# Two causal attention stages: the order of TensorE's work, paired exponentials, packed maxima

## The diff under test

- TensorE's order is a list made in advance by a small model of the engines (`order_of_products`): at each step the next of three queues (maxima, scores for a pair of heads, values of a step) whose inputs the model has ready first is taken, maxima first where they tie.
- Scores for exponentials are made and exponentiated for two heads at a time: 96 exponentials of a layer instead of 192, from two buffers of 2 x 512 instead of three of 512. The mask goes over pairs as well.
- Maxima are reduced from three buffers of 512 columns. Of each chunk's last 512 keys, narrow blocks of several heads share a buffer and a reduction (4 heads of 128, 2 of 256); the first 512 keys of chunk 1 are reduced apart, and `split_max` takes the larger of the two. A layer has 152 reductions instead of 128.
- `probs` has 12 buffers (three steps) instead of 8 (two).

The products, their columns and their types stay the same.

```diff
+STEPS = [(p, kt) for p, (_, qc) in enumerate(PHASES) for kt in range((qc + 1) * TILES)]
+FIRST_STEP = [STEPS.index((p, 0)) for p in range(len(PHASES))]
+PAIR = 2
+PAIRS = len(STEPS) * GH // PAIR
...
+def maxima_of(p):
+    work = []
+    for t in range(TILES):
+        if PHASES[p][1] == 1:
+            work += [(p, t, j, 1, 0, CH) for j in range(GH)]
+        width = (t + 1) * P
+        heads = CH // width
+        work += [(p, t, j, heads, PHASES[p][1] * CH, width) for j in range(0, GH, heads)]
+    return work
...
+ROW_LAG, MAX_BANKS, SCORE_PAIRS, PROBS = 2, 3, 2, 12
+BEHIND = PROBS // GH
...
+def order_of_products():
+    signal, place, split, late = 0.1, 3.2, 1.15, 1.0e9
+    now = vector = scalar = pool = 0.0
+    free, split_at, placed, exp_at, ready, summed, copied, stood = {}, {}, {}, {}, {}, {}, {}, {}
+    pair = item = step = done = 0
+    rows, order = [], []
+    def advance():
+        nonlocal scalar, pool, done
+        while True:
+            s = done // (GH // PAIR)
+            if rows and rows[0][0] <= done:
+                _, p, i, at = rows.pop(0)
+                scalar = max(scalar, at) + 0.25
+                free[i], placed[p] = scalar + signal, scalar + signal + place
+            elif done in stood and (s < BEHIND or s - BEHIND in summed):
+                p = STEPS[s][0]
+                if p > 0 and s == FIRST_STEP[p] + 1 and done % (GH // PAIR) == 1 and p - 1 not in copied:
+                    scalar = copied[p - 1] = max(scalar, summed[FIRST_STEP[p] - 1]) + 0.6
+                scalar = max(scalar, stood[done], summed[s - BEHIND] if s >= BEHIND else 0) + 0.17 + 0.86e-3 * PAIR * queries_of(s)[1]
+                exp_at[done] = ready[done] = scalar + signal
+                if queries_of(s)[2]:
+                    pool = max(pool, scalar + signal) + 0.41
+                    ready[done] = pool + signal
+                done += 1
+            else:
+                return
+    while pair < PAIRS or item < len(ITEMS) or step < len(STEPS):
+        advance()
+        starts = {}
+        if item < len(ITEMS):
+            starts["max"] = free.get(item - MAX_BANKS, 0 if item < MAX_BANKS else late)
+            if ITEMS[item][0] == "rows":
+                starts["max"] = max(starts["max"], split_at.get(ITEMS[item][1], late))
+        if pair < PAIRS:
+            s = pair // (GH // PAIR)
+            p = STEPS[s][0]
+            starts["scores"] = exp_at.get(pair - SCORE_PAIRS, 0 if pair < SCORE_PAIRS else late)
+            if pair == FIRST_STEP[p] * GH // PAIR:
+                starts["scores"] = max(starts["scores"], placed.get(p, late))
+            if s - step > BEHIND:
+                starts["scores"] = late
+        if step < len(STEPS) and (step + 1) * GH // PAIR <= pair:
+            p = STEPS[step][0]
+            starts["values"] = max(ready.get(step * GH // PAIR + i, late) for i in range(GH // PAIR))
+            if p > 0 and step == FIRST_STEP[p]:
+                starts["values"] = max(starts["values"], copied.get(p - 1, late))
+        kind = min(starts, key=lambda k: max(starts[k], now))
+        assert starts[kind] < late
+        now = max(now, starts[kind])
+        slow = 2 if now < 22 else 1
+        if kind == "scores":
+            now += slow * PAIR * (0.01 + 0.43e-3 * queries_of(pair // (GH // PAIR))[1])
+            stood[pair] = now + 0.22
+            order.append((kind, pair))
+            pair += 1
+        elif kind == "values":
+            now += slow * (0.2 + 1.67e-3 * queries_of(step)[1])
+            summed[step] = now + 0.22 + signal
+            order.append((kind, step))
+            step += 1
+        else:
+            what, n = ITEMS[item]
+            if what == "max":
+                p, t, j, heads, lo, width = MAXIMA[n]
+                now += slow * (0.44e-3 * heads * width + (0.065 * heads if lo == PHASES[p][1] * CH else 0.005))
+                vector = max(vector, now + 0.22) + 0.15 + 1.05e-3 * heads * width
+                free[item] = vector + signal
+                if n + 1 == MAXIMA_UP_TO[p]:
+                    vector += split
+                    split_at[p] = vector + signal
+            else:
+                now += slow * 0.17
+                rows.append((pair, n, item, now + 0.22))
+            order.append(("item", item))
+            item += 1
+    return order
+ORDER = order_of_products()
...
-    NP, TB = 8, 3
...
-        probs = sb("probs", [P, NP, CH])
-        mx = sb("mx", [P, 2, GH, TILES])
+        probs = sb("probs", [P, PROBS, CH])
+        mx = sb("mx", [P, 2, NC, GH, TILES])
         nm, rest = (sb(n, [P, GH, TILES]) for n in ("nm", "rest"))
         mst = sb("mst", [P, 2, GH, MP, TILES], BF16)
-        rows = sb("rows", [MP * PER_PHASE, 2, P], BF16)
-        ps_s = pb("ps_s", [P, 2, N])
-        ps_e = pb("ps_e", [P, TB, CH])
+        rows = sb("rows", [COLS, 2, P], BF16)
+        ps_s = pb("ps_s", [P, MAX_BANKS, CH])
+        ps_e = pb("ps_e", [P, SCORE_PAIRS, PAIR, CH])
...
+            def max_scores(i, n):
+                p, t, j, heads, lo, width = MAXIMA[n]
+                g, qc = PHASES[p]
+                if qc == 0 and (n == 0 or MAXIMA[n - 1][0] < p):
                     pe.wait_ge(m.stacked, (g + 1) * STACK_SIGNALS)
                 free(i)
-                keys, qt = keys_of(n), qc * TILES + t
-                q = qs[0:STK, g, j, qt * P:qt * P + P]
-                for lo in range(0, keys, CH):
-                    hi = min(lo + CH, keys)
-                    pe.matmul(ps_s[:, i % 2, lo:hi], q, ks[0:STK, g, j, lo:hi], start=True, stop=(hi < keys))
-                pe.matmul(ps_s[:, i % 2, keys - P:keys], m.above[:], m.identb[:], start=False, stop=True)\
-                  .then_inc(s_full, 1)
+                qt, last = qc * TILES + t, lo == qc * CH
+                for h in range(heads):
+                    a = h * width
+                    ins = pe.matmul(ps_s[:, i % MAX_BANKS, a:a + width], qs[0:STK, g, j + h, qt * P:qt * P + P],
+                                    ks[0:STK, g, j + h, lo:lo + width], start=True, stop=not last)
+                    if last:
+                        ins = pe.matmul(ps_s[:, i % MAX_BANKS, a + width - P:a + width], m.above[:], m.identb[:],
+                                        start=False, stop=True)
+                ins.then_inc(s_full, 1)
...
+            def scores(v):
+                s = v // HALF
+                p, kt = STEPS[s]
+                g = PHASES[p][0]
+                if v == FIRST_STEP[p] * HALF:
+                    pe.wait_ge(*rows_place(p))
+                if v >= SCORE_PAIRS:
+                    pe.wait_ge(exp_done, v - SCORE_PAIRS + 1)
+                lo, n, _ = queries_of(s)
+                for i in range(PAIR):
+                    j = v % HALF * PAIR + i
+                    ins = pe.matmul(ps_e[:, v % SCORE_PAIRS, i, 0:n], ks[0:ROWS, g, j, kt * P:kt * P + P],
+                                    qs[0:ROWS, g, j, lo:lo + n], start=True, stop=True)
+                ins.then_inc(st_full, 1)
...
-            for i in ITEMS_FIRST:
-                item(i)
             pe.wait_ge(m.stacked_ones, 16)
-            for u in range(UNITS):
-                scores(u)
-                for i in ITEMS_AFTER[u]:
-                    item(i)
-                if u % GH == GH - 1 and u >= GH:
-                    values(u // GH - 1)
-            values(GROUPS * NST - 1)
+            for kind, n in ORDER:
+                if kind == "scores":
+                    scores(n)
+                elif kind == "values":
+                    values(n)
+                elif ITEMS[n][0] == "max":
+                    max_scores(n, ITEMS[n][1])
+                else:
+                    max_rows(n, ITEMS[n][1])
...
-            for p in ROWS_FIRST:
-                rows_out(p)
-            for u in range(UNITS):
-                g, n = u // NEXP, queries_of(u)[1]
-                act.wait_ge(st_full, u + 1)
-                if u % GH == 0 and u // GH >= 2:
-                    act.wait_ge(pv_done, u // GH - 1)
-                act.activation(probs[:, u % NP, 0:n], ps_e[:, u % TB, 0:n], ACT.Exp, scale=HD ** -0.5).then_inc(exp_done, 1)
-                for p in ROWS_AFTER[u]:
-                    rows_out(p)
-                if u % NEXP == GH + 1 and g > 0:
-                    copy_out(g - 1, 1)
-                if u % NEXP == (TILES + 1) * GH + 1:
-                    copy_out(g, 0)
-            copy_out(GROUPS - 1, 1)
+            for v in range(PAIRS):
+                for p in range(len(PHASES)):
+                    if ROWS_BEFORE[p] == v:
+                        rows_out(p)
+                s = v // HALF
+                n = queries_of(s)[1]
+                if STEPS[s][0] > 0 and v == (FIRST_STEP[STEPS[s][0]] + 1) * HALF + 1:
+                    copy_out(STEPS[s][0] - 1)
+                act.wait_ge(st_full, v + 1)
+                if v % HALF == 0 and s >= BEHIND:
+                    act.wait_ge(pv_done, s - BEHIND + 1)
```

(126 more changed lines are left out.)

## The program it belongs to

```python
scores = jnp.einsum('bhqd,bhkd->bhqk', qn, kn) / jnp.sqrt(jnp.asarray(hd, x.dtype))
causal = jnp.tril(jnp.ones((C, C), bool))
scores = jnp.where(causal, scores, jnp.finfo(scores.dtype).min)
w = jax.nn.softmax(scores, axis=-1)
a = jnp.einsum('bhqk,bhkd->bhqd', w, v)
```

## Where the time went without the edit

| | |
|---|---|
| time, median of 3 | 1035.24 us |
| profiled execution, its time | 1029.49 us |
| profiled execution, its span | 1027.7 us |
| TensorE busy in the span | 824.6 us (80%) |
| VectorE busy | 630.9 us (61%) |
| ScalarE busy | 413.9 us (40%) |
| reductions to row maxima, layer 0 / layer 1 | 128 x 754 ns / 128 x 754 ns |
| exponentials, layer 0 / layer 1 | 192 x 493 ns / 192 x 492 ns |
| products for the exponentials, layer 0 / layer 1 | 58.3 / 58.7 us busy |

### Its profile

The page is one execution under the profiler, slowest core; times in us unless marked ns, Lnnn a source line. Parts: engine busy times, 40 slices in busy tenths (PEclk is TensorE's granted clock), DMA queues, the critical chain, the costliest instruction groups (busy, mean ns, idle before and its releaser), DMA issues. The chain is left out here.

```text
span 1027.7 us, 12729 instructions
## 1 busy us (share of the span) xinstructions
PE 824.6 (80%) x4306; PEld 515.1 (50%) x4306; DVE 630.9 (61%) x1272; ACT 413.9 (40%) x852; POOL 196.2 (19%) x352
## 2 busy tenths in 40 slices
PE   2526898898669976899888699766999999838797
PEld 1422333322558853333323579655556666536676
DVE  6787777650865477777742678745327674256575
ACT  4032366667432151466665454244112222124453
POOL 1533111322010021121231000010502222200053
PEclk9856699989879986799988899876999999969899
DMA  7107210000000056300000600089311111030001
GB/s 238 41 9 241 68 57 2 2 2 1 1 1 1 1 175 209 100 26 1 2 1 1 119 1 1 1 285 377 114 47 33 51 42 42 26 129 1 1 1 41
DMA packets 49524, 63.97 MB, mean 62 GB/s; under 512 B 12502, under 2 KB 34774, under 8 KB 49462
## 3 DMA queue, kind: packets, MB, share of 16 engines
q1 hardware_dynamic: 47590, 58.05, 18.3%
q0 software_dynamic: 1872, 5.13, 1.4%
HBM read 50.30 MB, written 15.51 MB: 64 GB/s over the span
## 5 line engine op out<-in xcount | busy, mean ns | idle before, releaser
L731 DVE TENSOR_REDUCE at0mx<-at0ps_s 128x1 f32<-128x128 f32 (+7 forms) x128 | 92.4, 754 | 36.7 <-PE at0ps_s L633 35.9
L731 DVE TENSOR_REDUCE at1mx<-at1ps_s 128x1 f32<-128x128 f32 (+7 forms) x128 | 92.3, 754 | 35.2 <-PE at1ps_s L633 34.1
L707 ACT ACTIVATE at0probs<-at0ps_e 128x512 f32<-128x512 f32 (+3 forms) x192 | 85.0, 493 | 52.7 <-PE at0ps_e L657 51.6
L707 ACT ACTIVATE at1probs<-at1ps_e 128x512 f32<-128x512 f32 (+3 forms) x192 | 84.8, 492 | 53.2 <-PE at1ps_e L657 52.1
L990 PE MATMUL f2ps<-gu_raw,f2xT_b 128*128 x184 | 82.9, 593 | 1.0 <-ACT f2xT_b L1065 1.0
L1083 ACT ACTIVATE f2sg<-f2ps 128x512 f32<-128x512 f32 x31 | 18.5, 598 | 134.1 <-PE f2ps L990 100.9
L632 PE MATMUL at0ps_s<-ks,qs 96*128 96x512 bf16 (+3 forms) x192 | 59.6, 371 | 10.8 <-DVE at0mx L731 6.1
L632 PE MATMUL at1ps_s<-ks,qs 96*128 96x512 bf16 (+3 forms) x192 | 58.9, 368 | 11.6 <-DVE at1mx L731 6.0
L657 PE MATMUL at1ps_e<-qs,ks 99*128 99x512 bf16 (+3 forms) x192 | 58.7, 356 | 3.8 <-ACT at1probs L707 2.1
L657 PE MATMUL at0ps_e<-qs,ks 99*128 99x512 bf16 (+3 forms) x192 | 58.3, 350 | 4.0 <-ACT at0probs L707 2.1
L720 POOL TENSOR_SCALAR_AFFINE_SELECT at1probs<-at1probs 128x128 f32<-128x128 f32 x128 | 36.6, 292 | 127.9 <-ACT at1probs L707 125.9
(11 more groups left out here) (391 smaller groups left out, 1823.1 us busy)
## 6 DMA issues: line engine op xcount, KB each, us to landing
gu_raw<-in_L_ffn_w_gate_up SPq DMA_DIRECT2D x8, 1024.0 KB, 12.7
scratch<-parts SPq DMA_DIRECT2D x8, 768.0 KB, 3.9
qs<-scratch SPq DMA_DIRECT2D x48, 128.0 KB, 2.7
ks<-scratch SPq DMA_DIRECT2D x48, 128.0 KB, 2.8
dn_raw<-in_L_ffn_w_down SPq DMA_DIRECT2D x8, 512.0 KB, 12.1
f2x_in<-slots_in SPq DMA_DIRECT2D x23, 129.0 KB, 2.1
slots_in<-in_c_empty SPq DMA_DIRECT2D x1, 2944.0 KB, 17.2
traw<-in_L_ffn_w_gate_up SPq DMA_DIRECT2D x1, 2048.0 KB, 11.9
```

The costliest lines, as they stand in the source:

```text
L707: act.activation(probs[:, u % NP, 0:n], ps_e[:, u % TB, 0:n], ACT.Exp, scale=HD ** -0.5).then_inc(exp_done, 1)
L731: dve.tensor_reduce(mx[:, p % 2, j, t:t + 1], ps_s[:, i % 2, 0:keys_of(n)], AX.X, ALU.max).then_inc(s_red, 1)
```

## A guess before measuring

TensorE was taken to bound both attention stages; about 8 us of waits and 2 us at the end saved, less 2 us of new waits, net 8 us a layer, 16 us in two: 1019 us, between 1002 and 1033 us.

## Measured

Faster: a run takes 5.0% less time than it did.

The change brought the time from 1035.1 us to 982.58 us, the median of 4 runs from 981.41 to 987.29. The ratio is 0.9502, with a 95% interval from 0.9471 to 0.9533: 52.5 us less, where 16 us had been forecast.

The account below looks back on a forecast made before the run.

Parts of the forecast that it names:

- TensorE bounds the middle, so its work stays and only its listed waits can go: Middle of the attention stages: TensorE busy 18.71 of 20 us; about 8 of 11.7 us of waits go in a layer.
- VectorE has slack, and 24 more reductions cost nothing on the path: Attention stages: the 24 further reductions of a layer fall on VectorE, busy 15.13 of 20 us, and cost nothing.
- The 2.0 us wait for the first split at the start stays: Start of the attention stage: TensorE's 2.0 us wait for the first split is not removed by the change.
- The end gives 2 us, from the third step and cheaper pairs: End of the stage, 225 to 245 us: three steps kept and pairs at 0.93 instead of 1.11 us save 2 us.
- 2 us of new waits for the pairs' buffers: Attention stage: a whole pair of scores must wait for a pair of buffers, 2 us set against the gain.
- The way to a slower time: Attention stages: model durations miss the chip's, the list holds products back, 5 us more a layer, 1045 us; slower: chance 0.13.

## Afterwards

### Why the prediction was right or wrong

The forecast was 1019 us, 16 us less than before; the kernel took 982.58 us, 52.5 us less. The direction was right, the size was not. The main cause of the gain is that VectorE's reductions to row maxima, which stood and waited in turn with TensorE, now follow one another: in layer 0 their busy time stayed at 92.4 and 90.7 us while the idle time before them fell from 36.7 to 17.4 us, of 25.1 us that the stage lost. Two parts of the change do that together. With TensorE's order alone put back to the old rule the kernel took 1006.0 us, and with the packing of narrow blocks alone taken out 1006.9 us, each about half of the way back to 1035.

**TensorE bounds the middle, so its work stays and only its listed waits can go.** This is the step that failed. The prediction took TensorE's 18.71 busy us of 20 (165 to 185 us of the span, at the full clock) for a full engine, and the rows of its waits for VectorE (11.7 us in a layer, of which 8 would go) for all that could be won in the middle. The waits that were counted did go, 10.8 us of the 11.7. But the stage of layer 0 lost 25.1 us: TensorE's idle time fell by 12.1 us, and its busy time by 13.0 us (141.46 to 128.51) for the same 904 products. By an estimate from the shortest spacing of the products in the traces, the products in that stretch of 20 us needed 17.1 us, not 18.71. In the whole stage TensorE stood 38.5 us before and 20.7 after, which is 18 of the 25 us; the other 7, at most, are products that ran at the lower clock before. The Trainium skill, in "Trainium Kernel Development and Optimization", section Best Practices, says to judge how far TensorE is from its limit by the arithmetic done and by the weight loads' busy share, and not by how busy its products look. This trace agrees: before the change the products' row was busy 87% of the stage, their own time at the granted clock fills 76% by the estimate, and the weight loads were busy 31%.

**VectorE has slack, and 24 more reductions cost nothing on the path.** Right for these 24 by luck, for a reason that was not given, and wrong as a reading. VectorE's 152 reductions took 1.7 us less than the 128: one over four heads of 128 columns takes 0.69 us, where four single ones took 0.28 us each. But VectorE had little room to spare. 15.13 us busy of 20 was the share of an engine that waits in turn, and the last phase's scores cannot start before its last maxima. Without the packing VectorE had 4.3 us more work in a layer, and the kernel was 24.3 us slower: the maxima of a phase came so late that TensorE stood 7.1 us at the transfer of their rows, against 1.6 us, with the clock down behind the longest of these waits. Whether that work set it off, or the emptier buffers that come with it, stays open.

**The 2.0 us wait for the first split at the start stays.** This was a misreading: the wait stood at the other end of the stage, before the transpose of the last phase's maxima at 225.42 us, behind VectorE's last reduction. It went with the new order: the kernel after shows no such wait behind its last reduction, and with the old order put back alone the transposes waited for a split eight times, 8.5 us together. The start, which the sum left as it was, lost 3.4 us in layer 0, from 16.5 to 13.1 us up to the first product for an exponential. With three buffers for maxima it took 13.1 us also when the old order was put back or the packing taken out, and with the new order and two buffers 16.3 us.

**The end gives 2 us, from the third step and cheaper pairs.** The term had the right parts and too small a size: from the last reduction's start to the last copy's, layer 0 went from 29.1 to 23.9 us. With only two steps kept the end took 29.6 us again, and the kernel 997.1 us. So the third step is worth 14.5 us, but only behind the new maxima: added to the order alone, with single exponentials and wide maxima, it gave nothing (1008.6 against 1007.4 us). The saving for a pair was met: 1.02 us for two heads of 512, where two single ones had taken 1.20 us (0.93 and 1.11 had been reckoned, from a median that lies under the 0.60 us of a single one of 512). The pairs were worth 4.3 us in all.

**2 us of new waits for the pairs' buffers.** They did not come: scores waited 1.8 us for exponentials, 2.1 us before.

**The clock was left out of the sum.** The mean granted clock of the two stages rose from 0.87 and 0.86 to 0.93 and 0.94. By the same estimate, products at the lower level cost at most 33.4 us in the two stages before and 16.3 after, so at most 17 of the 50 us are the clock. How much of this comes of the shorter waits is open: filling TensorE's lull ahead of the stage did not lift the clock, and no run changed the clock alone. The Trainium skill says, in "TensorE: Matmul & The Clock Gate", Part 1, that the clock is set by how busy TensorE has been recently. The traces fit that in one direction: without packing the clock was at 0.74 behind the 3.8 us wait, where the kernel after, without that wait, had 1.00.

**The way to a slower time**, a model that misses the chip's durations so that the list holds products back, did not happen: the products' waits for VectorE fell to 0.9 us.

### What to carry to other kernels

Where two engines hand buffers to one another, look at the idle time of both: if each waits for the other in turn, neither busy share shows the limit. Price TensorE's products by the shortest spacing of their starts and compare the sum with the stretch; here 107 us of products stood in a stage of 162. A static order is worth as much as the chain behind it lets it be. Taken out one at a time, the order, the packing, the third step and the pairs cost 23.5, 24.3, 14.5 and 4.3 us, more together than the 52.5 us of the whole, and the third step gave nothing beside the order alone. So judge such parts by taking each out of the whole, as well as by adding each alone, and do not add them up.

### What the runs showed of the hardware

Forty more reductions of narrow blocks in a layer, 4.3 us of VectorE's time, went with 24.3 us of the kernel, by waits at transfers and a lower clock. The granted clock of TensorE went with its waits: the end of layer 0's attention, behind the last reduction, ran at 0.89 before and at 1.00 after. Products put into a lull did not lift it: with 3.66 us busy of 4 the clock read 0.50, and it stayed there until past 116 us. One reduction over four blocks of 128 columns with four results took 0.69 us, as long as one over 512 columns with one result.
